# A two-layer graph network: the first edge list cut to 640 columns and sorted by a truncated bitonic network

## The edit

The lists get 640 and 924 columns in place of 784 and 780. The first list's keys fill exactly 128 rows of five stripes of 128 columns, without padding, and a new network of 17 levels sorts them: seven levels within the stripes, then ten levels that each turn the keys into a layout across the rows, take up to ten strides there, turn them back and take seven. At the end the sorted keys stand in the layout of the runs, so that the store to memory and the load back go. Odd widths are met by strides that leave part of the columns out and by extra small pieces in two levels. Tables of signs for the turns are made by GpSimd. The second list is sorted as before (1024 columns), beside 160 groups in place of 196. The own part moves from `sort_first_list` into the first 150 groups of `edges_of_layer0`, one unit of four tiles in every sixth group, with `h` loaded back from memory; all 196 searches now come after the second list's sort.

```diff
-        first, second = 784, 780
+        first, second = WIDE, 924                      # STRIPES = 5, WIDE = 640
...
+BANKS = ((0, 3), (3, 5))
+WALKED_LEVELS = 7
+LEVELS = 17
...
+def sort_wide(of, dve):
+    def min_max(low, high, low_to, high_to, done):
+        dve.tensor_tensor(low_to, low, high, ALU.min).then_inc(done, 1)
+        dve.tensor_tensor(high_to, low, high, ALU.max).then_inc(done, 1)
...
+    def compare_before_turn(parts):
+        reach(dve, of.compared, n)
+        low, high, low_to, high_to = *halves(keys[place][:], 1), *halves(keys[1 - place][:], 1)
+        for b0, b1 in parts:
+            at = slice(b0 * P // 2, b1 * P // 2)
+            min_max(low[:, at], high[:, at], low_to[:, at], high_to[:, at], of.merged)
...
+    def take_across(level):
...
+        def take(k, p0, p1, b0, b1, target):
+            bank = of.banks[k][:].rearrange("p (b c) -> p b c", c=P)[:, b0 - BANKS[k][0]:b1 - BANKS[k][0], p0:p1]
+            target, factor = (a[:, STRIPES * p0:STRIPES * p1].rearrange("p (c b) -> p b c", b=STRIPES)[:, b0:b1]
+                              for a in (target, flip))
+            dve.tensor_tensor(target, bank, factor, ALU.mult).then_inc(of.emptied, 1)
...
+    def take_walked():
+        for k, (b0, b1) in enumerate(BANKS):
+            dve.wait_ge(of.turned, 2 * turns + k + 1)
+            dve.tensor_copy(keys[1 - place][:, b0 * P:b1 * P], of.banks[k][:, 0:(b1 - b0) * P]).then_inc(of.emptied, 1)
...
+    for level in range(1, WALKED_LEVELS + 1):
+        compare(1 << (level - 1), mirrored=True)
+        for j in range(level - 2, -1, -1):
+            if level == WALKED_LEVELS and j == 0:
+                compare_before_turn(BANKS)
+            else:
+                compare(1 << j)
+    for level in range(WALKED_LEVELS + 1, LEVELS + 1):
+        take_across(level)
+        for j in range(level - WALKED_LEVELS - 1, -1, -1):
+            if j == 0:
+                compare_before_turn(((0, STRIPES),))
+            elif 1 << j == GROUP:
+                compare_far()
+            else:
+                compare(1 << j, WIDE if j < 7 else GROUP)
+        take_walked()
+        for j in range(WALKED_LEVELS - 1, -1, -1):
+            if j or level == LEVELS:
+                compare(1 << j)
+            else:
+                compare_before_turn(BANKS)
...
+def turn_wide(of, pe):
+    for level in range(WALKED_LEVELS + 1, LEVELS + 1):
+        for k, (b0, b1) in enumerate(BANKS):
+            pe.wait_ge(of.merged, merged)
+            for b in range(b0, b1):
+                turn = pe.transpose(of.banks[k][:, (b - b0) * P:(b - b0 + 1) * P],
+                                    of.keys[place][:, b * P:(b + 1) * P], of.mem.ident)
+            turn.then_inc(of.turned, 1)
...
+        stripes = of.keys[place][:].rearrange("p (c b) -> p b c", b=STRIPES)
+        for k, (b0, b1) in enumerate(BANKS):
+            for b in range(b0, b1):
+                turn = pe.transpose(of.banks[k][:, (b - b0) * P:(b - b0 + 1) * P], stripes[:, b, :], of.mem.ident)
+            turn.then_inc(of.turned, 1)
...
-            store_keys(of, sp)
-            load_sorted(of, sp)
...
-            for portion, _ in enumerate(sort_keys(of, dve)):
-                if portion % 10 == 4 and 1 <= portion // 10 <= batches:
-                    scale_and_shift(portion // 10 - 1)
+            for stride, _ in enumerate(sort_wide(of, dve)):
+                if stride % 8 == 5 and 1 <= stride // 8 <= batches:
+                    scale_and_shift(stride // 8 - 1)
...
-SORT_ROUNDS = 47
-SEARCH_EVERY = 3
+ROW_ROUNDS = 38
...
-    return 2 if g < SORT_ROUNDS and g % 3 == 2 else 1
+    return 2 if g < ROW_ROUNDS and g % 2 == 1 else 1
+OWN_EVERY = 6
...
+    start, end = group_of_portion(s, PORTIONS_BEFORE_SEARCH) + 2, s.groups - 2
+    at = {start + i * (end - start) // len(tiles): (*tile, i) for i, tile in enumerate(tiles)}
...
+                for u, first_tile, tiles in unit_at(g, 1):          # TensorE
+                    pe.wait_ge(h_loaded[u % 2], (u // 2 + 1) * 16)
+                    for t in range(tiles):
+                        mm = pe.transpose(search.bank[:, t * P:(t + 1) * P], node_h[:, u % 2, t, :], mem.ident)
+                for u, first_tile, tiles in unit_at(g, 3):
+                    pe.wait_ge(node_hT_ready, u + 1)
+                    for t in range(tiles):
+                        pe.matmul(bank, mem.ident, mem.x[:, at:at + D], start=True, stop=False)
+                        mm = pe.matmul(bank, node_hT[:, t, :], mem.w_own[:], start=False, stop=True)
```

More of the change, by code:

```diff
@@ L16 @@
 J = GROUP // P
+STRIPES = 5
+WIDE = STRIPES * P
 NODE_BITS = 14
@@ L115, in make_sort @@
         semaphore(name + x) for x in ("keys_made", "compared", "merged", "turned", "emptied", "stored", "landed"))
-    of.keys = [ctx.enter_context(nc.sbuf_tensor(f"{name}key{k}", [P, ROW], F32)) for k in range(2)]
+    of.both_keys = ctx.enter_context(nc.sbuf_tensor(name + "keys", [P, 2 * ROW], F32))
+    of.keys = [of.both_keys[:, k * ROW:(k + 1) * ROW] for k in range(2)]
     of.runs, of.field = of.keys[0][:, 0:edges.columns], of.keys[1][:, 0:edges.columns].bitcast(I32)
@@ L234, in load_sorted, with unpack @@
         "(p t) -> p t", t=of.edges.columns)).then_inc(of.landed, 16)
-def unpack(of, dve, unpacked, index_made, segments_made, mask_made):
+def unpack(of, dve, runs, field, unpacked, index_made, segments_made, mask_made):
     mem, n, T = of.mem, of.edges.n, of.edges.columns
     mask = mem.mask[n]
-    bits, src = of.runs.bitcast(I32), mem.segments[n]
-    dve.wait_ge(of.landed, 16)
+    bits, src = runs.bitcast(I32), mem.segments[n]
     dve.tensor_scalar(mem.index[n][:], bits, PAD, None, ALU.bitwise_and).then_inc(index_made, 1)
-    dve.tensor_scalar(of.field, bits, NODE_BITS, PAD, ALU.logical_shift_right, ALU.bitwise_and
+    dve.tensor_scalar(field, bits, NODE_BITS, PAD, ALU.logical_shift_right, ALU.bitwise_and
                       ).then_inc(unpacked, 1)
     dve.wait_ge(unpacked, 1)
-    dve.tensor_copy(src[:], of.field).then_inc(segments_made, 1)
+    dve.tensor_copy(src[:], field).then_inc(segments_made, 1)
     yield
@@ L254, in unpack, with make_wide_sort @@
     yield
+BANKS = ((0, 3), (3, 5))
+WALKED_LEVELS = 7
+LEVELS = 17
+WALKED_STEPS = WALKED_LEVELS * (WALKED_LEVELS + 1) // 2
+def make_wide_sort(ctx, semaphore, nc, mem, edges):
+    of = Memory()
+    of.edges, of.mem = edges, mem
+    of.keys_made, of.compared, of.merged, of.turned, of.emptied, of.flips_made = (
+        semaphore("wide_" + x) for x in ("keys_made", "compared", "merged", "turned", "emptied", "flips_made"))
+    of.keys = [ctx.enter_context(nc.sbuf_tensor(f"wide_key{k}", [P, WIDE], F32)) for k in range(2)]
+    of.flips = ctx.enter_context(nc.sbuf_tensor("wide_flips", [P, LEVELS - WALKED_LEVELS, WIDE], F32))
+    of.first_sign = ctx.enter_context(nc.sbuf_tensor("wide_first_sign", [P, STRIPES], F32))
+    of.banks = [ctx.enter_context(nc.psum_tensor(f"wide_bank{k}", [P, GROUP], F32)) for k in range(2)]
+    return of
@@ new lines, in upwards, with negated, flip_places @@
+def upwards(level, c):
+    bit = level - WALKED_LEVELS
+    return level == LEVELS or (c >> bit) % 2 == ((WIDE - 1) >> bit) % 2
+def negated(level):
+    turns = [upwards(level - 1, c) != upwards(level, c) for c in range(WIDE)] + [False]
+    starts = [c for c in range(WIDE) if turns[c] and not (c and turns[c - 1])]
+    return [(c, turns.index(False, c) - c) for c in starts]
+def flip_places(level):
+    quarter, stretches = 1 << (level - WALKED_LEVELS - 1), negated(level)
+    if WIDE % (4 * quarter) == 0:
+        assert stretches == [(c, 2 * quarter) for c in range(quarter, WIDE, 4 * quarter)]
+        return [lambda row: row.rearrange("p (g four j) -> p g four j", four=4, j=quarter)[:, :, 1:3, :]]
+    return [lambda row, a=a, n=n: row[:, a:a + n] for a, n in stretches]
@@ new lines, with make_flips, make_wide_keys @@
+FLIP_MEMSETS = 1 + sum(len(flip_places(level)) for level in range(WALKED_LEVELS + 1, LEVELS + 1))
+def make_flips(of, pool):
+    pool.memset(of.flips[:], 1.0).then_inc(of.flips_made, 1)
+    pool.wait_ge(of.flips_made, 1)
+    for level in range(WALKED_LEVELS + 1, LEVELS + 1):
+        for place in flip_places(level):
+            pool.memset(place(of.flips[:, level - WALKED_LEVELS - 1, :]), -1.0).then_inc(of.flips_made, 1)
+def make_wide_keys(of, dve, signs_made):
+    rows_src, rows_dst = of.mem.rows[0]
+    bits = of.keys[1][:].bitcast(I32)
+    dve.tensor_scalar(bits, rows_src[:], NODE_BITS, ONE_BIT, ALU.logical_shift_left, ALU.bitwise_or
+                      ).then_inc(of.keys_made, 1)
+    dve.wait_ge(of.keys_made, 1)
+    dve.tensor_tensor(bits, bits, rows_dst[:], ALU.bitwise_or).then_inc(of.keys_made, 1)
+    dve.wait_ge(of.keys_made, 2)
+    dve.wait_ge(*signs_made)
+    dve.tensor_tensor(of.keys[0][:].rearrange("p (b r) -> p b r", r=P), of.keys[1][:].rearrange("p (b r) -> p b r", r=P),
```

(216 more changed lines are left out.)

3 lines of the change are left out of this document (removed).

## The computation

```python
edge_index = jnp.stack([src, dst])
h = jnp.maximum(_layernorm(x, axis=-1), 0.0)
x = x + _L0_gnn_ref(h, fc_w, fc_b, weights_matrix, edge_index)
h = jnp.maximum(_layernorm(x, axis=-1), 0.0)
x = x + _L1_gnn_ref(h, edge_index, edge_attr_128, W_msg, b_msg, W_upd, b_upd, gamma, beta)

def _L0_gnn_ref(input_matrix, fc_w, fc_b, weights_matrix, adjacency):
    edge_src, edge_trg = adjacency[0], adjacency[1]
    neighbors_repr = jax.nn.relu(input_matrix[edge_trg] @ fc_w + fc_b)     # 128 -> 512
    agg = jax.ops.segment_max(neighbors_repr, edge_src, num_segments=n_nodes)
    agg = jnp.maximum(agg, 0.0)
    return jnp.concatenate([input_matrix, agg], axis=1) @ weights_matrix

def _L1_gnn_ref(x, edge_index, edge_attr, ...):
    msg = jax.nn.relu(jnp.concatenate([x[src], edge_attr], axis=-1) @ W_msg + b_msg)
    summed = jax.ops.segment_sum(msg, dst, num_segments=n)
    ...                                                # mean, update, layernorm, relu(h + x)
```

## Baseline

| what | before |
|---|---|
| median of three runs | 4730.43 us |
| profiled execution, its own time | 4739.84 us |
| its span | 4737.9 us |
| PE / DVE / ACT / POOL busy | 3453.2 / 2693.6 / 1227.4 / 3318.1 us |
| first and last gather of layer 0 start at | 264.6 and 2265.1 us |
| mean granted TensorE clock, share of full speed | 0.894 |

### Profiler output for the unedited kernel

The page is one execution under the profiler, slowest core; times in us unless marked ns, Lnnn a source line. Parts: engine busy times, 40 slices in busy tenths (PEclk is TensorE's granted clock), DMA queues, the critical chain, the costliest instruction groups (busy, mean ns, idle before and its releaser), DMA issues. The chain is left out here.

```text
span 4737.9 us, 59829 instructions
## 1 busy us (share of the span) xinstructions
PE 3453.2 (73%) x14260; PEld 2090.3 (44%) x14260; DVE 2693.6 (57%) x6082; ACT 1227.4 (26%) x3269; POOL 3318.1 (70%) x3452
## 2 busy tenths in 40 slices
PE   3468888888889999999677666666666666666644
PEld 2433444433344444444465444444444444444433
DVE  9878888888666666666565333333333333333337
ACT  6501111111112222222364222222222222222223
POOL 0057777777777777777575777777777777777765
PEclk8789999999999999999898888888888888888866
DMA  4046677767777777777686555555555555555534
GB/s 118 28 169 245 245 253 252 255 249 262 255 262 262 264 263 262 263 262 261 199 245 198 159 156 157 156 159 154 160 157 154 159 157 158 157 158 157 158 104 123
DMA packets 356627, 925.78 MB, mean 195 GB/s; under 512 B 82350, under 2 KB 136022, under 8 KB 306424
## 3 DMA queue, kind: packets, MB, share of 16 engines
q1 hardware_dynamic: 178376, 556.12, 31.8%
q0 software_dynamic: 119296, 264.20, 21.2%
q10 hardware_dynamic: 58800, 103.64, 6.5%
HBM read 383.83 MB, written 539.80 MB: 195 GB/s over the span
## 5 line engine op out<-in xcount | busy, mean ns | idle before, releaser
L839 POOL DMA_INDIRECT e_rows<-h_dram,index x1564 | 1524.9, 975 | 739.1 <-issue 476.6
L750 POOL DMA_INDIRECT e_rows<-message_dram,e_staged x1564 | 1480.4, 947 | 505.4 <-issue 448.9
L888 DVE SCALAR_TENSOR_TENSOR e_best<-e_best,mask,e_z 128x512 f32<-128x512 f32 x1564 | 1168.8, 747 | 526.6 <-PE e_z L924 427.5
L924 PE MATMUL e_z<-fc_w,e_hT 128*128 128x512 f32 x3128 | 1447.7, 605 | 0.1
L1114 PE MATMUL e_z<-e_rows,ident_wide 128*128 128x512 f32 x782 | 543.5, 784 | 509.3 <-DMA e_rows<-message_dram,e_staged 508.5
L924 PEld LDWEIGHTS e_z<-fc_w,e_hT 128*128 128x128 f32 x3128 | 573.9, 194 | 565.3 <-issue 484.1
L1174 DVE SCALAR_TENSOR_TENSOR e_total<-e_total,mask,e_message 128x128 f32<-128x128 f32 x1564 | 542.8, 347 | 273.9 <-ACT e_message L1144 101.3
L945 ACT COPY e_hT<-e_turned 128x512 f32<-128x512 f32 x391 | 229.1, 586 | 1674.3 <-PE e_turned L916 1651.0
L743 DVE COPY e_staged<-index 128x4 int32 (+1 forms) x392 | 74.4, 190 | 983.9 <-PE e_z L1117 980.6
L1117 PEld LDWEIGHTS e_z<-wm_attr,e_attrT 128*128 128x128 f32 x3128 | 507.1, 230 | 258.2 <-issue 258.2
L1144 ACT ACTIVATE e_message<-e_z 128x512 f32<-128x512 f32 x391 | 227.6, 582 | 1070.4 <-PE e_z L1117 1066.4
(11 more groups left out here) (171 smaller groups left out, 2489.9 us busy)
## 6 DMA issues: line engine op xcount, KB each, us to landing
best_dram<-e_best SPq DMA_DIRECT2D x391, 1024.0 KB
result_dram<-e_total ACTq DMA_DIRECT2D x391, 256.0 KB
e_attr<-in_edge_attr_dram SPq DMA_DIRECT2D x391, 224.0 KB
e_rows<-h_dram,index POOLq DMA_INDIRECT x1564
e_rows<-message_dram,e_staged POOLq DMA_INDIRECT x1564
e_attr<-in_edge_attr_dram SPq DMA_DIRECT2D x391, 30.0 KB
h_dram<-h SPq DMA_DIRECT2D x14, 448.0 KB
after_own<-own_dram SPq DMA_DIRECT2D x14, 448.0 KB
```

Source lines behind the costliest of these rows:

```text
L750: pool.indirect_dma_start(rows[:, ch, j, :], None, table, bass.IndirectOffsetOnAxis(staged[:, ch, j:j + 1], 0)).then_inc(landed[ch], 16)
L839: pool.indirect_dma_start(rows[:, ch, j, :], None, mem.h_dram, bass.IndirectOffsetOnAxis(mem.index[edges.n][:, c + j:c + j + 1], 0)).then_ ...
L888: dve.scalar_tensor_tensor(best[:, ch, j, :], state, mem.mask[edges.n][:, c + j:c + j + 1], z[j][:], ALU.add, ALU.max).then_inc(scanned, 1)
L924: pe.matmul(z[j][:], hT[:, k, j, :], mem.fc_w[:], start=True, stop=True).then_inc(z_ready[j], 1)
```

## On the chip

Faster: a run takes 1.3% less time than it did.

The kernel takes 4666.72 us (median of four runs, 4666.29 to 4667.72) against 4731.11 us before in the same runs: a ratio of 0.9865, with a 95% interval from 0.9849 to 0.9880, or 64.4 us less.

What follows compares the result with a forecast made beforehand. VectorE was to set the pace until the first gather, GpSimd from there. Gathers starting some 45 us earlier, less about 6 us for the second sort, were netted at about 43 us less: 4687 us, range 4668 to 4709 us.

Steps and rivals of the forecast that it cites:

- the narrower strides: First list's sort: 153 strides fall from 1.33 us to an estimated 0.92 us each, 204 us to about 141 us, 63 us less.
- the price of the turns: First list's sort: 20 turns instead of 14, at 2.5 us each, 51 us in all, put 15 us back.
- a denser schedule beside the edges: Second list's sort: 57 portions in its first 38 groups, up to a sixth of a stride more per group, about 6 us.
- The own part cost nothing: Gathers of layer 0: twelve TensorE instructions of about 0.31 us in every sixth group, 0.6 us a group, were to fit.
- The keys' way to memory and back and the shorter unpacking: After the first sort: 5.2 us of waiting for the keys fall away, and about 1 us of shorter unpacking.
- The 4 us in which ScalarE was to hold VectorE's first statistics: First stage: VectorE reaches the first batch's statistics sooner, where ScalarE may hold it for about 4 us.
- The strongest way to the other side: Gathers: 25 units of own work delay turning gathered rows, GpSimd waits for buffers; 3.7 us each adds 93 us, about 4780 us.

## Looking back

### Why it was faster by half more than predicted

**The main cause, the narrower strides, was sized right.** The first sort's strides run over 320 columns an operation instead of 512, and that brought nearly all of the gain. The prediction put 153 strides of 0.92 us where 153 of 1.33 us had been, 63 us less. From the first stride to the end of the last the sort took 244.4 us before and 184.6 us after; without the turns that is 207.4 us and 144.0 us, so 63.4 us less. That the network is the cause, and not the shorter first list or the own part's move, a run shows in which only the old network was put back, with its padding and its way through memory: it took 4721.5 us, 54.8 us more than the full change, and its first gather started at 256.4 us instead of 202.6 us. Without the turns its sort took 207.1 us, as before.

**What failed first: the price of the turns.** The prediction put 15 us back for 20 turns instead of 14, at 2.5 us each (which make 50 us, where it set down 51). The 20 turns took 40.6 us, 2.03 us each, against 37.1 us before: 3.5 us back. Two things were misread. In the rows of groups by line the 12.5 us of idle time ahead of the signed turns looked like an even price of a turn; in the timeline of before, twelve turns take 1.5 to 2.1 us and two take 5.5 us and 7.5 us, because TensorE had the own part's matmuls in front of them. The timelines of VectorE and of TensorE before, at these two turns:

```profile
196.24 1.29 DVE L167 TENSOR_TENSOR sort_key<-turned_keys,flip 128x512 f32<-128x512 f32 x2 [4.14 <-PE turned_keys L203]
227.67 1.29 DVE L167 TENSOR_TENSOR sort_key<-turned_keys,flip 128x512 f32<-128x512 f32 x2 [6.15 <-PE turned_keys L203]
```

```profile
195.38 0.39 PE L459 MATMUL own_bank<-w_own,hT 128*128 128x128 f32 x2
195.60 1.04 PE L203 MATMUL turned_keys<-ident_wide,sort_key 128*128 128x128 f32 x8
...
226.81 0.39 PE L459 MATMUL own_bank<-w_own,hT 128*128 128x128 f32 x2
227.03 1.04 PE L203 MATMUL turned_keys<-ident_wide,sort_key 128*128 128x128 f32 x8
```

Moving the own part took these waits away as well: with the old network and no own part beside it the 14 turns took 29.7 us. So 7.4 us came back with the own part's leaving, and the six further turns by themselves cost 10.9 us (40.6 - 29.7). And the guessed wait behind an unsplit last stride was too long: TensorE transposes five stripes in 1.33 us, and VectorE waits for 0.4 to 1.0 us of a turn.

**What failed second: 6 us for a denser schedule beside the edges.** The prediction added VectorE's extra portions in the first 38 groups to the path. They cost nothing there: from the first gather to that of group 38 it took 201.8 us before and 200.9 us after. (Its own sum was off as well: a sixth of 1.33 us in 38 groups is 8.4 us.) GpSimd sets this stage's pace. Its row after:

```profile
L1008 POOL DMA_INDIRECT e_rows<-h_dram,index x1564 | 1521.7, 973 | 666.9 <-issue 476.4 <-POOLq L86 190.5
```

Between the first gather and the last, GpSimd waited for nothing but its own issue: 476.4 us over 1563 gaps, 0.305 us each; the other 190.5 us lie ahead of the first gather. No buffer ever came free too late. VectorE's work in this stage still has a price, in the length of the gathers: from 600 to 800 us after, while VectorE sorts the second list, 154 of them take 153.38 us, 0.996 us each; later, without that sort, GpSimd's 302.41 us for 321 make 0.942 us each:

```profile
1200.00:1600.00 400.00, 363.12 (x1232) 177.35 (x1233) 266.90 (x453) 86.09 (x287) 302.41 (x321) 0.99 0.73 262
```

Until that sort ends, the 238 gathers that ran beside one of its minima or maxima took 1.10 us in the mean and the 370 others 0.945 us, which makes about 38 us in all. Before, it was 1.10 us for 253 and 0.949 us for 394, again about 38 us: both kernels make the same 336 minima and maxima for the second list. So a denser schedule should move this price and add none, which fits the two times to group 38. That the sort is what lengthens these gathers is read from their coincidence; no run takes it out.

The own part cost nothing that can be seen here, as the prediction had it: with it put back into the first stage, the gathers took 1997.9 us, with it beside them 1997.1 us.

**Smaller terms.** The keys' way to memory and back and the shorter unpacking were put at about 6 us; from the end of the sort to the first gather it took 10.7 us before and 5.0 us after, 5.7 us less. The 4 us in which ScalarE was to hold VectorE's first statistics stood on no row and did not appear: VectorE took them at 25.96 us without a wait. Not foreseen was a late start: the first stride began at 13.07 us instead of 9.46 us, because VectorE's first small operation stood for 4.44 us beside GpSimd's fill of the sign tables. Together: 63.4 - 3.5 + 5.7 - 3.6 = 62.0 us, the whole move of the first gather. The predicted terms for this stage, 63 - 15 + 5.2 + 1 - 4, add to 50 us, which the prediction set down as "some 45"; less the 6 us they make 44, near its net of 43 us. The late start hid part of the miss: without it the gain would have lain still further above the forecast.

**The gain split in two.** The two choices, the network and the place of the own part, were run in all four ways (first gather at, and time; in the corner of before the lists are also 784 and 780 columns and the searches run earlier):

| | own part in the first stage | own part beside the edges |
|---|---|---|
| network of before | 264.6 us, 4727.7 us | 256.4 us, 4721.5 us |
| new network | 212.3 us, 4676.3 us | 202.6 us, 4666.7 us |

The network is worth 52 to 54 us of the first gather's start in either column, the own part's move 8 to 10 us in either row; they add up. The last time is from another set of runs than the other three, in which the median of before was 3.4 us higher, so differences in time are good to a few us, while the starts of the first gather come from the traces.

**The strongest way to the other side**, that the own part delays the turning of the gathered rows, did not occur: none of GpSimd's 1563 gaps is longer than 0.32 us, so it never waited for a buffer.

### What to carry to other kernels

Price a synchronisation between two engines from the timeline of single ones, not from the group's idle sum: a few waits behind an unrelated queue can make most of the sum, and they go when that queue is emptied. Before adding work to the path of a pipelined stage, look whether its pacing engine waits for anyone at all; one that is idle only for its own issue has room for more beside it. Then compare the lengths of its own instructions with and without that work beside them, as a wait does not show that price. A network of narrower strides can pay for more turns: here 153 strides, each 0.41 us shorter, stand against six more turns at 2 us.

### What the runs showed of the hardware that was not expected

GpSimd's contiguous fill keeps VectorE's first `tensor_scalar` out. After, from the start, in GpSimd's and VectorE's timelines:

```profile
1.63 5.42 POOL L309 MEMSET wide_flips<- 128x6400 f32 x1
7.11 4.67 POOL L313 MEMSET wide_flips<- 128x320 f32 x12
```

```profile
2.69 4.44 DVE L716 TENSOR_SCALAR bit<-row_number 128x128 int32<-128x128 int32 x1
2.83 5.75 DVE L716 TENSOR_SCALAR bit<-row_number 128x128 int32<-128x128 int32 x7
```

The operation ends at 7.13 us, when the fill that began at 1.63 us ends; alone it takes 0.21 us. The Trainium skill, in "SBUF — State Buffer", section "Who interferes with whom", states that VectorE in a 2-port mode, which `tensor_scalar` can enter, and GpSimd exclude each other, and that whoever issues first has the shared ports for the whole instruction. By that rule the trace agrees. When the fill comes in ten instructions, back to back, the wait is 4.80 us, to the end of the last of them. Behind the fill GpSimd writes the negative signs, first in pieces with gaps between them; beside these the last six of VectorE's eight operations are through by 8.58 us, about 0.24 us each. Why VectorE gets in between those and not between the ten is not shown.

TensorE's clock shows in the transposes themselves. Five of them, after 6 us without work, take 1.33 us; right behind the own part's matmuls the same five take 0.71 us (45.01 us in the run with the own part put back). TensorE's timeline after:

```profile
91.59 1.33 PE L459 MATMUL wide_bank<-ident_wide,wide_key 128*128 128x128 f32 x5 [6.98 <-DVE wide_key L340]
98.86 1.34 PE L468 MATMUL wide_bank<-ident_wide,wide_key 128*128 128x128 f32 x5 [5.95 <-DVE wide_key L340]
```

In the run with the own part put back the granted clock (the third number from the end) was 1.00 where the five start 0.11 us apart, and 0.50 from 54.5 to 57.5 us, where the matmuls behind 5.70 us without work start 0.21 us apart. These are its two levels, 2.4 and 1.2 GHz:

```profile
45.00:46.00 1.00, 0.72 (x7) 0.48 (x5) 0.36 (x1) 0.00 (x0) 0.00 (x0) 1.00 0.00 0
54.50:57.50 3.00, 2.97 (x14) 3.00 (x15) 1.80 (x6) 2.95 (x16) 0.00 (x0) 0.50 0.52 156
```

The Trainium skill, in "TensorE: Matmul & The Clock Gate", section "What's actually happening", states that the idle state is the throttled one and that activity releases it; the two durations agree. The profile's clock column misleads in the trace after: it reads 1.00 for 40 to 198 us, where the transposes start 0.21 us apart, but that trace holds no clock record before 220.4 us. In a stretch with few matmuls the durations tell more than the column. At the higher level a turn across the rows was shorter, 1.72 us instead of 2.06 us, where the own part did not run into it; the own part's delays cost more than that gave.
